# Attention values moved beside the turned probabilities, and four changes at the edges of the stages

## What was changed

1. In each attention slot TensorE multiplies the values before `general`, not behind it, and of unit `s - 4` instead of `s - 3`. So a slot runs scores, turned probabilities, values, projection. On VectorE `normalise` stands behind the slot's `maxima`, and on ScalarE the first copy of the projected values moves from slot 3 to slot 4.
2. In the first body, where no batch is at scores yet, the norm of the next batch comes in slots 1 and 3 instead of 5, 6 and 8.
3. For the last convolution head VectorE and GpSimd leave out their adds, and TensorE gathers all nine terms by transposing and accumulating them in another bank. The head's mean and variance come ahead of the low part of `zT`.
4. The first expert weights are loaded ahead of the bias rows, and the first hidden product waits only for its own low weights.

```diff
 POOL, attention
-                    if s == 6 and b0:
+                    if s == (6 if b2 else 1) and b0:
                         newton(b0)
 ACT, attention
-                    if s in (3, 5) and b1:
-                        t = (3, 5).index(s)
+                    if s in (4, 5) and b1:
+                        t = (4, 5).index(s)
 DVE, attention
+                    if b2:
+                        maxima(b2, s)
                     now = group_at(s, 6, b2, b3)
                     if now:
                         normalise(*now)
-                    if b2:
-                        maxima(b2, s)
-                    if s == 5 and b0:
+                    if s == (5 if b2 else 1) and b0:
                         norm_stats(b0)
-                    if s == 8 and b0:
+                    if s == (8 if b2 else 3) and b0:
                         norm_apply(b0)
 PE, attention
                     if now:
                         turn_inv(*now)
-                    general(s, b0, b1, b3)
                     if s == 7 and b2 and not b1:
                         turn_context(0)
                     if s == 4 and b3 and not b2 and not b1:
                         turn_context(1)
-                    if s < 3 and b3:
-                        values(b3, s + 9)
-                    if s >= 3 and b2:
-                        values(b2, s - 3)
+                    if s < 4 and b3:
+                        values(b3, s + 8)
+                    if s >= 4 and b2:
+                        values(b2, s - 4)
+                    general(s, b0, b1, b3)
 convolution (is_last(head): head CH - 1)
-                if tail:                               # POOL, the four adds
+                if tail and not is_last(tail):
-                if conv:                               # DVE, the add into acc
+                if conv and not is_last(conv):
-                    dve.tensor_tensor(rows, backwards(out_bank[:]), res, ALU.add)
+                    dve.tensor_tensor(rows, backwards((kT_bank if is_last(tail) else out_bank)[:]), res, ALU.add)
...
+                if tail and is_last(tail):             # DVE, ahead of zT_lo
+                    norm_mean_var(tail, 1)
...
+                if tail and is_last(tail):             # PE
+                    pe.wait_ge(S["squares_done"], CH)
+                    pe.wait_ge(S["pairs_done"], 2 * CH)
+                    for k in range(KT):
+                        pe.wait_ge(S["terms_done"], tail.n * 4 + (k + 1))
+                        for n in range(9):
+                            ins = pe.matmul(kT_bank[:, k * P:(k + 1) * P], terms[tail.parity][:, k, n * P:(n + 1) * P], ident[:],
+                                            start=(n == 0), stop=(n == 8), is_transpose=True)
+                    ins.then_inc(S["acc_turned"], 1)
 experts
+            stage(0)                                   # SP
             for n, e in enumerate(expert):
                 sp.dma_start(b1_rows[:, n, :], ...)
-            stage(0)
...
+                    if j == 0 and n == 0:              # DVE, behind the low part of w1
+                        ins.then_inc(w1_first, 1)
...
-                        if parity == 0:                # PE, hidden(j)
+                        if it == 0 and j == 0:
+                            pe.wait_ge(w1_first, 1)
+                        elif parity == 0:
                             pe.wait_ge(w_ready, e * FT + (j + 1))
```

More of the change, by code:

```diff
@@ L849, in head, with is_last @@
         return Head(self.k + (self.parity + d) // 2, (self.parity + d) % 2)
+def is_last(head):
+    return isinstance(head.n, int) and head.n == CH - 1
 def conv_schedule(body):
@@ L1164, in body @@
                     rows, res = (t[:].rearrange("p (k c) -> p k c", k=KT) for t in (out_rows, res_rows))
-                    dve.tensor_tensor(rows, backwards(out_bank[:]), res, ALU.add).then_inc(S["out_done"], 1)
+                    dve.tensor_tensor(rows, backwards((kT_bank if is_last(tail) else out_bank)[:]), res, ALU.add).then_inc(S["out_done"], 1)
                     dve.wait_ge(S["out_done"], tail.n + 1)
                     norm_stats(tail, 1, out_rows[:])
+                if tail and is_last(tail):
+                    norm_mean_var(tail, 1)
                 if out:
@@ L1173, in body @@
                     norm_mean_var(front, 0)
-                if tail:
+                if tail and not is_last(tail):
                     norm_mean_var(tail, 1)
@@ L1228, in body @@
                     convolve(conv, 3)
-                if tail:
+                if tail and is_last(tail):
[7 more added lines that the diff above has]
+                    ins.then_inc(S["acc_turned"], 1)
+                elif tail:
                     pe.wait_ge(S["half_summed"], tail.n * 4 + 4)
@@ L1295, in experts @@
         w_staged0, w_staged1 = ([sem(f"w_staged{e}_{i}") for i in range(2)] for e in range(2))
-        w_high0, w_high1, w_ready = sem("w_high0"), sem("w_high1"), sem("w_ready")
+        w_high0, w_high1, w_ready, w1_first = sem("w_high0"), sem("w_high1"), sem("w_ready"), sem("w1_first")
         z_loaded = [sem(f"z_loaded{i}") for i in range(2)]
```

## What the kernel has to compute

```python
x = x + attn(layernorm(x))                     # x: (16, 256, 512), 16 heads of 32, rotary, causal softmax
x = x + xattn(ctx, ctx, layernorm(x), ssm, D)  # long convolution of k*v pairs, times q
x = x + ffn(layernorm(x))                      # 2 of 8 experts, chosen once by summed router logits

def attn(x):
    q, k, v = split(x @ Wqkv.T + bqkv)
    att = softmax(causal(rope(q) @ rope(k).T * HD ** -0.5))
    return (att @ v) @ Wo.T + bo
```

## Where the time went without the edit

| what | value |
|---|---|
| time, median of 3 runs | 2589.36 us (2587.85 to 2590.73) |
| the profiled execution | 2588.39 us, span 2586.7 us |
| TensorE busy | 2490.0 us (96%), granted clock 0.987 on average |
| attention | 0 to about 745 us of the span |
| convolution | about 745 to 1170 us |
| experts | about 1170 us to the end |
| TensorE busy in 120 to 680 us | 559.2 of 560 us |
| TensorE waits for `x_in` of the second batch (L707) | 7.6 us, once |
| TensorE waits for the router's `zT_lo` (L1224) | 5.7 us, 3 times |
| TensorE waits for the last head's `terms` of GpSimd (L1237) | 1.6 us, once |
| TensorE waits for `b_rows`, then for the first `w_lo` (L1550, L867) | 6.6 and 3.2 us |

### Profiler output for the unedited kernel

One profiled execution on the slowest core, in us unless ns is written; L12 is line 12 of the kernel. 1 busy time (PEld: TensorE's weight loads), 2 busy tenths in 40 slices (PEclk: granted clock), 3 DMA queues, 4 the chain that ended last, 5 costly groups with the idle time before them and its releaser, 6 DMA issues.

```text
span 2586.7 us, 42491 instructions
## 1 busy us (share of the span) xinstructions
PE 2490.0 (96%) x14728; PEld 2118.2 (82%) x14728; DVE 1141.0 (44%) x1989; ACT 1127.7 (44%) x2825; POOL 726.4 (28%) x675
## 2 busy tenths in 40 slices
PE   6999999999979999987999999999999999999998
PEld 5888888888768999986888888888888888888887
DVE  4666666666668899874212211221222112211221
ACT  3776767676756666654322222222222222222222
POOL 3435353535338888860000000000820000000000
PEclk8999999999989999998999999999999999999999
DMA  6676767676635556644401110112221101110100
GB/s 147 94 123 98 122 97 122 97 122 98 111 87 152 168 163 174 170 139 163 163 1 65 65 66 1 65 65 69 86 90 65 54 13 65 65 42 24 65 17 17
DMA packets 129939, 233.64 MB, mean 90 GB/s; under 512 B 12312, under 2 KB 20792, under 8 KB 129824
## 3 DMA queue, kind: packets, MB, share of 16 engines
q1 hardware_dynamic: 125104, 223.12, 36.2%
q0 software_dynamic: 2560, 8.39, 1.0%
q10 hardware_dynamic: 2160, 0.53, 0.1%
HBM read 131.18 MB, written 50.50 MB: 70 GB/s over the span
## 4 chain that ended last, share of the span: by engine, by line
PE 54%; DMA 0%; DVE 0%; ACT 0%; issue 0%; SPq 0%; DVEq 0%; ACTq 0%
PE moe_bank L867 18%; PE moe_bank L869 18%; PE moe_bank L868 18%; DMA w_stage<-in_w 0%; DVE w_lo L1504 0%; ACT L1448 0%; SPq L1371 0%; SPq L1375 0%; DVE x_rows L1535 0%; ACT w_hi L1434 0%; DVE h_lo L1518 0%; SPq L1363 0%; ACT hid L1448 0%; ACT h_hi L1452 0%; DVE tile_sum L1467 0%
## 5 line engine op out<-in xcount | busy, mean ns | idle before, releaser
L1518 DVE TENSOR_TENSOR h_lo<-hid,h_hi 128x512 fp32r<-128x512 f32 x256 | 182.7, 714 | 1076.9 <-ACT h_hi L1452 1076.9
L1448 ACT ACTIVATE hid<-moe_bank,b_cols 128x512 f32<-128x512 f32 x256 | 176.6, 690 | 1022.4 <-PE moe_bank L869 1022.4
L867 PE MATMUL moe_bank<-z_hi,w_hi 128*128 128x512 f32 x1024 | 399.8, 390 | 3.2 <-DVE w_lo L1504 3.2
L867 PE MATMUL moe_bank<-w_hi,h_hi 128*128 128x512 f32 x1024 | 398.8, 389 | 1.2 <-DVE h_lo L1518 1.2
L868 PE MATMUL moe_bank<-z_lo,w_hi 128*128 128x512 f32 x1024 | 399.5, 390 | 0.0
L869 PE MATMUL moe_bank<-z_hi,w_lo 128*128 128x512 f32 x1024 | 399.4, 390 | 0.0
L868 PE MATMUL moe_bank<-w_lo,h_hi 128*128 128x512 f32 x1024 | 398.9, 390 | 0.0
L869 PE MATMUL moe_bank<-w_hi,h_lo 128*128 128x512 f32 x1024 | 398.8, 389 | 0.0
L396 ACT ACTIVATE probs<-attn_bank,neg_max 128x128 f32<-128x128 f32 (+1 forms) x512 | 209.9, 426 | 42.9 <-DVE neg_max L535 39.5
L867 PEld LDWEIGHTS moe_bank<-z_hi,w_hi 128*128 128x128 f32 x1024 | 192.8, 188 | 43.0 <-issue 3.3
L867 PEld LDWEIGHTS moe_bank<-w_hi,h_hi 128*128 128x128 f32 x1024 | 192.3, 188 | 41.5 <-DVE h_lo L1518 1.6
(11 more groups left out here) (191 smaller groups left out, 4683.9 us busy)
## 6 DMA issues: line engine op xcount, KB each, us to landing
q_stack<-r_hi SPq DMA_DIRECT2D x64, 256.0 KB, 5.5
k_stack<-r_hi SPq DMA_DIRECT2D x64, 256.0 KB, 6.7
z_hi<-zT_d SPq DMA_DIRECT2D x16, 1024.0 KB, 7.6
z_lo<-zT_d SPq DMA_DIRECT2D x16, 1024.0 KB, 9.7
x_rows<-x_d SPq DMA_DIRECT2D x16, 1024.0 KB, 8.4
x_in<-in_x SPq DMA_DIRECT2D x16, 512.0 KB, 4.0
q_stack<-r_lo SPq DMA_DIRECT2D x32, 256.0 KB, 7.0
k_stack<-r_lo SPq DMA_DIRECT2D x32, 256.0 KB, 8.2
```

The costliest lines, as they stand in the source:

```text
L867: pe.matmul(out, lhs[0], rhs[0], start=first, stop=False)
L1448: act.activation(hid[:, j % 2, :], h_bank[j % 4][:], ACT.Gelu_apprx_tanh, bias=b1_cols[:, e, j:j + 1]).then_inc(h_bank_free, 1)
L1518: dve.tensor_tensor(h_lo[:, j % 2, :], hid[:, j % 2, :], h_hi[:, j % 2, :].bitcast(F32), ALU.subtract).then_inc(h_low, 1)
```

## Measured

The kernel now needs 0.53% more time.

The kernel takes 2601.54 us after the change (median of 6 runs, 2597.11 to 2606.95) and 2589.22 us before it on the same chip (6 runs): ratio 1.0053 [1.0042, 1.0063], 12.3 us slower. The profiled execution of after took 2598.28 us.

What follows compares the result with a forecast made beforehand. It took TensorE as fully busy mid-attention, with slots at 4.42 us either way; about 2 us lost at masked scores and 0.5 in the tail, against 2 to 2.5 from the norm and 0.4 from first weights: 2587 us, range 2577 to 2594.

Steps and rivals of the forecast that it cites:

- there the change counts only through what one matmul group costs behind another: Middle of the attention, 120 to 680 us: TensorE has no idle time, so only costs between neighbouring matmul groups count.
- The sum over the seams: Attention slot on TensorE: costs of scores, turn, values and projection behind one another, 4.42 us before and after.
- masked scores: Attention slots followed by a masked score: nothing comes back, about 0.1 us lost twice per batch, about 2 us in all.
- the early norm: First body: TensorE's 7.62 us wait for the second batch's norm gives way to one for stacked keys, gaining 2 to 2.5 us.
- the first weights: First expert weights come 1 us earlier, but the first output waits on the third weights' copies: 0.4 us.
- The named rival: Attention: projection pays 0.1 us more behind the values in each of 128 slots, giving 2600 us; chance of slower 0.17.
- The last head: Last convolution head: 1.6 us wait on GpSimd goes, 24 more transposes cost 2.6 to 5 us, partly covered: about zero.
- The attention's tail: End of the attention: perhaps 0.5 us lost.

Runs made afterwards that it cites:

- the edges alone: Changed kernel with the attention's order put back as before, keeping early norm, last head and first weights: 2591.66 us, ratio 1.0007 to the kernel before.

## Afterwards

### Why the prediction was wrong

It forecast 2587 us (2577 to 2594), no change, and the kernel took 2601.54, 12.3 us more than before. The main cause is that multiplying the values one unit further back holds each of the two `probsT` buffers a slot longer. ScalarE's copy of the next turned probabilities waits for it, the copy of the inverted sums queues behind, and TensorE's next turn waits for the bank which that copy empties. With a third buffer and nothing else, the changed kernel took 2590.73 us against 2590.07 of the kernel before, ratio 1.0001 [0.9991, 1.0011]; on the kernel before, the third buffer did nothing (1.0001 [0.9991, 1.0011]).

1. **The step that failed** is "there the change counts only through what one matmul group costs behind another", drawn from TensorE having no idle time in the middle of the attention. A full engine says that all waits are covered now, not by how much. In slot 9, where nothing holds the copies, they have 0.29 us to spare: in the changed kernel with the third buffer the next turn is 1.94 us away and they need 1.65, and in the kernel before it is 1.93 us away. With two buffers the change made them 0.84 us later. The body rose from 43.14 to 43.85 us, and to 43.06 with the third buffer: 0.79 us per body, 0.57 of it in slot 9 and 0.23 in slot 0. Over 14 bodies that is 11 of the 12.9 us by which the third buffer brought the end of the attention forward (764.5 to 751.6). With the copy of the inverted sums queued ahead of the late copy instead, slot 9 took 4.71 us, but slots 0 and 11 grew and the kernel still took 2598.54 us. By which way the late copy reaches those two slots is not shown.
2. **The sum over the seams was right.** It added up what each group costs behind another and came to 4.42 us per slot either way (its four terms for the old order give 4.43). With the wait out of the way, the new order's body takes 43.06 us, the old one's 43.14. The 2 us that it charged where masked scores follow a projection did not show up: slots 2 and 5, where they do, took 4.65 us in both orders. The terms outside the slots did not give the forecast either: 2 to 2.5 us gained by the early norm and 0.4 by the first weights, against 2 lost at the masked scores and 0.5 in the tail, leave about 0.2 us, so 2589 us and not 2587. That slip is not the miss.
3. **The named rival had the time and not the cause.** It said 2600 us if the projection paid 0.1 us more behind the values in each of 128 slots. The projection does pay 0.1 us there, but the next scores get it back, as the sum had it, so it was luck that the rival's time lay near the measured one. A seam's price could not have gone with a third buffer, as the order of the matmuls was the same.
4. **The early norm was mis-signed.** A gain of 2 to 2.5 us was expected, because the stacked keys were to land about 2.5 us before TensorE's restart at 54.3. But in the kernel before they landed only at 54.6, behind that restart, and after the change at 57.4: the first scores came at 57.5 instead of 56.1. The norm stands on VectorE ahead of the low part of the first rotated queries, for which the queue waits to start the first stack. That low part started 1.8 us later (40.94 instead of 39.18) and itself took 1.74 us instead of 0.69; why it took longer is not shown. VectorE after the change:

```profile
39.03 1.99 DVE L517 TENSOR_SCALAR x_in<-x_in,mean_var,rstd 128x512 f32<-128x512 f32 x2
40.94 2.58 DVE L562 TENSOR_TENSOR r_lo<-q_rot,r_hi 128x512 fp32r<-128x512 f32 x2
```

The queue's issues after the change:

```profile
42.76 1.35 SPq L260 DMA_DIRECT2D q_stack<-r_hi  x2
...
46.11 0.60 SPq L260 DMA_DIRECT2D k_stack<-r_lo  x1
```

and before it:

```profile
39.94 1.35 SPq L260 DMA_DIRECT2D q_stack<-r_hi  x2
...
45.07 0.62 SPq L260 DMA_DIRECT2D k_stack<-r_lo  x1
```

The last of these six transfers took 9.5 us to land before and 11.3 after, so the keys were there at 54.6 and 57.4: both times about 14.6 us behind the first issue (40.59 to 55.2 in the kernel before with a third buffer, 14.6 us too). The landing moves with the first issue (2.8 us later), not with the last (1.0 us).

5. **The last head** was put at zero and gained 0.6 to 2.3 us: from the turn of `z_rows` ahead of its sums to the one behind them, TensorE took 9.43 us before and 7.17 after (7.16 with the edges alone, 8.83 with the third buffer). The 24 transposes more were put at 2.6 to 5 us. In the trace of after all 36 took 4.0 us, at a granted clock of 1.00; with the third buffer they took 5.65, at 0.70 on average, and that is the difference between 7.17 and 8.83.
6. **The first weights** were put at 0.4 us. From the router's sum to the first expert matmul it took 10.8 us before, 10.4 after, and 10.3 to 11.5 in the variants with the same code there: too small to tell. TensorE's wait for the first low weights fell from 3.2 to 1.2 us, but its wait for the bias rows, whose loads now stand behind the first weights, rose from 6.6 to 8.3. All edges together, with the attention's order left as before, gave 2591.66 us, ratio 1.0007 [0.9997, 1.0016].
7. **The attention's tail** was put at 0.5 us lost. From the last regular body's slot 3 to the convolution it took 79.1 us before (80.2 with the edges alone, 79.6 in the kernel before with a third buffer), 83.4 after, and 81.1 with the third buffer: 4.3 us lost, about half of it by the same late release, as TensorE's wait for the copy of the turned probabilities ahead of turning the last inverted sums (L701) is 2.0 us after, and 0.2 us before and with the third buffer. What makes up the rest is not shown.

The Trainium skill, Perfetto Trace Analysis, Identifying Performance Opportunities (Optimization Strategy), says that the same gap repeating on the engine that should be saturated can mean too few buffers. The trace agrees: 12 waits of TensorE for the inverted sums, of up to 0.4 us, in the middle of the attention, which one more buffer removed. The Trainium skill, TensorE: Matmul & The Clock Gate, Part 1 (Architectural detail: the array is 16× 32×32, not 1× 128×128), says that ScalarE works strictly in order. The trace agrees: the inverse copy, whose input was turned from 438.22, started at 439.75 behind the late probability copy, and slot 9 fell from 5.27 to 4.71 us once it was queued ahead of that copy.

### What to carry to other kernels

Where a consumer moves one stage back in a software pipeline, count the buffers of what it consumes: in this kernel one stage more of lifetime needed one buffer more, or the producer waited in the slot where the consumer ran. Then follow what is queued in order behind that producer, and price it in the slot with the least filler work, here the one without a projection, not in the average slot. A fully busy engine says nothing of how close the others are to holding it up; that is read from the distance between a release and its use on the other engines.

### What the runs showed of the hardware that was not expected

- The seam between the values and the projection is symmetric. The 32-column values and the full-width projection cost about 0.1 us more at their border in either order: before, the last projection matmul stood 0.21 us ahead of the values (406.32 to 406.53) where 0.12 is usual, and after, the first one takes 0.22 behind them where the next takes 0.11. A reordering of the groups alone, with the wait out of the way, moved a body by 0.08 us of 43. The weight loads (PEld) of the changed kernel differ at these borders. Behind the values TensorE's loader idles 0.20 us and starts together with its matmul (406.36); behind the projection the next load starts at 409.01, 0.22 us ahead of its matmul (409.23). That the late load is the price is not shown: in the kernel before, the projection's first load behind the turned probabilities, all full-width, was as late (403.47 for 403.49), and that seam cost 0.09 us too. The two loads of the changed kernel:

```profile
406.36 0.19 PEld L639 LDWEIGHTS attn_bank<-wT_hi,xT_hi 128*128 128x128 f32 x1 [0.20 <-issue]
...
409.01 0.42 PEld L664 LDWEIGHTS attn_bank<-k_stack,q_stack 96*128 96x128 f32 x2
```

- The last transfer out of a train of six (256 KB each) landed by the train: 14.6 us from the first issue to the last landing in three kernels, whether the last was issued 5.1, 3.8 or 3.4 us behind the first.
- Transposes in a row went at 0.11 us each at a granted clock of 1.00, the upper of the two levels (36 in 4.0 us), and at 0.22 us each at 0.50, the lower one (12 in 2.62 us in the kernel before, behind 5.5 us in which TensorE was busy for 1.74). In two of six traces the same 36 took 5.65 us, at 0.70 on average, though with the third buffer the clock had been 1.00 in the 6.5 us ahead of them, as it was in the changed kernel. What made the difference is not shown.
